# A fused decoder kernel: attention weights applied to an on-chip table of context times folded value weights, with the scans redistributed

### What is the reference?

```python
# selective scan: 256 channels, 16 states
dA  = exp(dt[..., None] * A)
dBu = (dt * u)[..., None] * Bm[:, :, None, :]
h_t = dA_t * h + dBu_t                      # over 256 steps
y   = einsum('lbin,bln->bli', h_seq, Cm) + u * D
x   = layernorm(x + (y * silu(gate)) @ out_proj_w.T)

# cross attention: 8 heads, 1024 keys, context width 96
sim  = einsum('hid,hjd->hij', q @ Wq, ctx @ Wk) * scale   # sharpened by 1.5 about its mean
attn = softmax(sim, axis=-1)
out  = einsum('hij,hjd->hid', attn, ctx @ Wv)
x    = layernorm(x + out @ Wout + bout)

# experts: sigmoid router, top 2 of 8, relu squared
x    = layernorm(x + moe(x))
```

### Which lines change?

The value table `vals` (keys by head by output column, 1024 x 8 x 128) is computed once from the context and the folded weight. `weigh` multiplies the exponentials, now as the stationary operand, 128 queries at a time, with a head's tile of this table, straight into `gb` in the layout of tokens by output columns. The copy to `g_t` and `weigh_values` are gone. The last output column of the table holds ones, so that it yields the sum of exponentials; the folded weight is shifted by its last column (`shifted_weights`), which the layer norm that follows cancels. VectorE reads `gb` once for a pair of heads. B and C rows are held for eight states at a time, and loaded in two halves of a sequence. The experts of a sequence run in slots 4 to 7 of the next iteration (before: 5, 6, 7 and slot 0 of the one after). The scans get other slots, and the statements of all engines another order.

```diff
-SCANS = [(4, None, None), (5, 6, None), (7, 8, 9), (10, 11, 12), (None, None, 13), (14, 15, None), (None, None, 0), (1, 2, 3)]
-DECAYS = [(5, None, None), (6, 7, None), (8, 9, 10), (11, 12, 13), (14, None, None), (15, None, None), (None, 0, 1), (2, 3, 4)]
+SCANS = [(4, None, None), (5, 6, 7), (8, 9, None), (10, 11, 12), (13, None, None), (14, 15, None), (None, None, 0), (1, 2, 3)]
+DECAYS = [(5, None, None), (6, 7, 8), (9, 10, None), (11, 12, 13), (14, None, None), (15, None, None), (None, 0, 1), (2, 3, 4)]
-EXPERT_SLOTS = (5, 6, 7, 0)
+EXPERT_SLOTS = (4, 5, 6, 7)
+HALF = N // 2
...
+            def rows_loaded(j, c):
+                s, k = slice(4 * c, 4 * c + 4), slice(4 * c % HALF, 4 * c % HALF + 4)
+                if due(past := N * j + 4 * c + 4 - HALF):
+                    sp.wait_ge(hc_ready, past)
+                sp.dma_start(b_all[:, k, :], bc_dram[s, :].partition_broadcast(128)).then_inc(bc_loaded[c], 16)
+                sp.dma_start(c_all[:, k, :], bc_dram[N + 4 * c:N + 4 * c + 4, :].partition_broadcast(128)) \
+                    .then_inc(bc_loaded[c], 16)
...
+            def first_values(k):
+                kt, half = k // 2, k % 2
+                if k >= 2:
+                    pe.wait_ge(vals_set, k - 1)
+                mm(st[half][:, :], ctx_t[:, 128 * kt:128 * kt + 128], wvo[:, 4 * half:4 * half + 4, :].rearrange("p h c -> p (h c)"),
+                   start=True, stop=True).then_inc(vals_full, 1)
...
             def weigh(g, h, c, pairs):
                 kt = CH * (h % 2) + c
                 pe.wait_ge(p_ready, CH * g + c + 1)
                 if kt == 0:
                     if due(pairs):
-                        pe.wait_ge(g_t_ready, pairs)
-                m = mm(gb[0:CD + 1, :], ctx_1[:, kt, :], p_t[:, kt, :, :].rearrange("p a q -> p (a q)"), start=kt == 0, stop=kt == KT - 1)
+                        pe.wait_ge(acc_added, pairs)
...
+                for a in range(2):
+                    for qt in range(QT):
+                        k = H * (QT * a + qt)
+                        m = mm(gb[:, k:k + H], p_t[:, kt, a, 128 * qt:128 * qt + 128], vals[:, kt, 2 * (h // 2) + a, :],
+                               start=kt == 0 and k == 0, stop=kt == KT - 1, skip_group_check=True)
                 if kt == KT - 1:
-                    m.then_inc(g_full, 1)
+                    m.then_inc(z_full, 1)
...
-            def weigh_values(i, g, h, hd, pairs):
...
-                for qt in range(QT):
-                    m = mm(mb[:, (H + 1) * qt:(H + 1) * qt + H + 1], g_t[:, ph % 2, 128 * qt:128 * qt + 128],
-                           wvo[:, ph, :], start=True, stop=True)
-                m.then_inc(z_full, 1)
...
+            def keep_values(k):
+                kt, half = k // 2, k % 2
+                act.wait_ge(vals_full, k + 1)
+                fn(vals[:, kt, 4 * half:4 * half + 4, 0:H - 1], st[half][:, :].rearrange("p (h c) -> p h c", h=4)[:, :, 0:H - 1],
+                   ACT.Copy).then_inc(vals_set, 1)
...
-                    if valid_head(g - 1) and hd % 2 == 0:
-                        act.wait_ge(g_full, pairs)
-                        fn(g_t[:, :, :], gb[0:CD + 1, :].rearrange("p (a q) -> p a q", a=2), ACT.Copy).then_inc(g_t_ready, 1)
...
+            def shifted_weights():
+                dve.wait_ge(others_loaded, OTHERS)
+                dve.wait_ge(consts_set, CONSTS)
+                v.tensor_tensor(vals[:, 0, :, 0:H - 1], wo[:, :, 0:H - 1], wo[:, :, H - 1:H].to_broadcast([128, HEADS, H - 1]), ALU.subtract) \
+                    .then_inc(wo_shifted, 1)
...
-                    if valid_head(g - 2):
-                        dve.wait_ge(z_full, g - 1)
-                        z = mb[:, 0:QT * (H + 1)].rearrange("p (q c) -> p q c", q=QT)
-                        v.reciprocal(rden[:, :], z[:, :, H]).then_inc(rden_ready, 1)
...
+                    if valid_head(g - 2) and h % 2 == 0:
+                        dve.wait_ge(z_full, pairs)
+                        z = gb[:, :].rearrange("p (a q c) -> p a q c", a=2, q=QT)
+                        v.reciprocal(rden[:, :, :], z[:, :, :, H - 1]).then_inc(rden_ready, 1)
...
+                        for qt in range(QT):
+                            v.scalar_tensor_tensor(acc[:, qt, 0:H - 1], z[:, 0, qt, 0:H - 1], rden[:, 0, qt:qt + 1],
+                                                   acc[:, qt, 0:H - 1], ALU.mult, ALU.add).then_inc(acc_half, 1)
+                        dve.wait_ge(acc_half, QT * pairs)
+                        for qt in range(QT):
+                            m = v.scalar_tensor_tensor(acc[:, qt, 0:H - 1], z[:, 1, qt, 0:H - 1], rden[:, 1, qt:qt + 1],
+                                                       acc[:, qt, 0:H - 1], ALU.mult, ALU.add)
+                        m.then_inc(acc_added, 1)
```

The order of VectorE in slot 6, where the scan's output is projected and added to the input, becomes (statements cut to their first line):

```diff
                     if valid(js) and h == 6:
                         ...
                         v.tensor_tensor(y[:, :, :], ysum[:, :, :], gate[:, :, :], ALU.mult).then_inc(y_ready, 1)
                     scan_part(0)
-                    if valid(js) and h == 6:
-                        dve.wait_ge(mb_full, back_base(js) + 1)
-                        ... res1, moments(0, js, res1)
                     read_part(0)
                     add_part(0)
                     row_max(g + LEAD, 0)
                     scan_part(1)
...
                     read_part(1)
                     add_part(1)
+                    if valid(js) and h == 6:
+                        dve.wait_ge(mb_full, back_base(js) + 1)
+                        ... res1, moments(0, js, res1)
...
+                    if valid(js) and h == 6:
+                        normalise(0, js, x1, res1)
                     scan_part(2)
```

More of the change, by code:

```diff
@@ L48, in valid_head, with at, value_parts @@
     return not isinstance(g, int) or 0 <= g < B * HEADS
+def at(i, k):
+    return isinstance(i, int) and i == k
+def value_parts(h):
+    return range(2 * KT * h // FIRST, 2 * KT * (h + 1) // FIRST)
 def due(count):
@@ L357, in iteration @@
                     sp.dma_start(x_t[:, :], d["x_t"][jn]).then_inc(x_t_loaded, 16)
+                if valid(jo):
+                    sp.wait_ge(normed[2], QT * (jo + 1))
+                    sp.dma_start(out_dram[jo], out_tok[:, :, :]).then_inc(out_stored, 16)
+                if valid(js):
+                    rows_loaded(js, 3)
                 if valid(jf):
+                    for c in range(4):
+                        if due(past := 32 * jf):
+                            sp.wait_ge(bc_loaded[c], past)
                     sp.wait_ge(xn_ready, jf + 1)
@@ L362, in iteration @@
                     sp.wait_ge(bc_stored, 16 * (jf + 1))
[L363 to L373, removed]
+                    for c in range(2):
+                        rows_loaded(jf, c)
             run_pipeline(sp, iteration, other_weights, before=-2)
@@ L389, in fold @@
                         m.then_inc(fold_full, 1)
+                pe.wait_ge(wo_shifted, 1)
                 for h in range(HEADS):
                     half = (sums, gaps)[h // 4]
-                    m = mm(half[0:CD, 128 * (h % 4):128 * (h % 4) + 128], wv_t[:, h, :], wo[:, h, :], start=True, stop=True)
+                    m = mm(half[0:CD, 128 * (h % 4):128 * (h % 4) + 128], wv_t[:, h, :], vals[:, 0, h, :], start=True, stop=True)
                     if h % 4 == 3:
@@ L531, in iteration @@
                     experts = valid(je) and h in EXPERT_SLOTS
+                    if valid(js) and h == 7:
+                        pe.wait_ge(normed[0], QT * (js + 1))
+                        pe.wait_ge(mb_drained, back_base(js) + 1)
+                        for qt in range(QT):
+                            m = nc.tensor.transpose(mb[:, 128 * qt:128 * qt + 128], x1[:, qt, :], ident[:, :])
+                        m.then_inc(mb_full, 1)
+                    if at(i, -1) and h < FIRST:
+                        for k in value_parts(h):
+                            first_values(k)
                     if valid_head(g - 1):
                         weigh(g - 1, (hd - 1) % HEADS, 2, pairs)
[L534 to L541, removed]
                     if valid(jf) and h == 3:
@@ L544, in iteration @@
                         pe.wait_ge(mb_drained, front_base(jf) + 3)
-                        values_read(g - 2)
                         mm(mb[0:G3, 0:L], group_mean[:, :], xd_sq[:, :], start=True, stop=True).then_inc(mb_full, 1)
+                    if valid_head(g):
+                        scores(g, hd, 0)
+                    if valid_head(g + 2):
+                        rows(g + 2)
+                    if valid_head(g + LEAD) and h == HEADS - 1:
+                        queries(i, g, h, nh)
                     if valid_head(g + LEAD) and h < HEADS - 1:
                         queries(i, g, h, nh)
[L549 to L557, removed]
                     if valid_head(g - 1):
                         weigh(g - 1, (hd - 1) % HEADS, 3, pairs)
+                    if valid_head(g + LEAD) and h < HEADS - 1:
```

(125 more changed lines are left out.)

275 lines of the change are left out of this document (98 added, 177 removed).

### What does the profiler show before the change?

One profiled execution on the slowest core, in us unless ns is written; L12 is line 12 of the kernel. 1 busy time (PEld: TensorE's weight loads), 2 busy tenths in 40 slices (PEclk: granted clock), 3 DMA queues, 4 the chain that ended last, 5 costly groups with the idle time before them and its releaser, 6 DMA issues.

```text
span 1481.7 us, 23254 instructions
## 1 busy us (share of the span) xinstructions
PE 1328.5 (90%) x5696; PEld 873.8 (59%) x5696; DVE 1284.5 (87%) x2990; ACT 1032.0 (70%) x2330; POOL 604.3 (41%) x517
## 2 busy tenths in 40 slices
PE   4137999999999999999999999999999999989996
PEld 3024656666575666666565666656566666657664
DVE  4989899999999999999999999999999999986333
ACT  4436777777877777686877777687777767765652
POOL 3644435344543444344444434345353524441000
PEclk9556999999999999999999999999999999999997
DMA  7030303021211203021210302021110302100000
GB/s 244 8 118 24 99 4 119 4 87 40 87 40 32 89 4 118 7 86 39 86 35 4 120 4 95 29 86 39 55 66 4 121 1 87 36 4 1 5 0 8
DMA packets 33875, 79.08 MB, mean 53 GB/s; under 512 B 4864, under 2 KB 16448, under 8 KB 33824
## 3 DMA queue, kind: packets, MB, share of 16 engines
q1 hardware_dynamic: 33376, 78.29, 16.1%
q10 hardware_dynamic: 448, 0.20, 0.1%
HBM read 75.86 MB, written 2.62 MB: 53 GB/s over the span
## 4 chain that ended last, share of the span: by engine, by line
PE 49%; DVE 27%; issue 10%; ACT 4%; DVEq 1%; ACTq 0%
PE gb L422 17%; DVE state L965 13%; DVE state L973 5%; PE st L412 5%; PE st L413 5%; PE st L414 5%; PE fb L476 3%; PE gaps L435 3%; PE sums L445 3%; DVE ysum L979 3%; PE mb L515 3%; DVE acc L1153 2%; PE mb L576 1%; DVE acc L1103 1%; PE fb L461 1%
## 5 line engine op out<-in xcount | busy, mean ns | idle before, releaser
L422 PE MATMUL gb<-p_t,ctx 128*97 128x512 f32 x1024 | 539.8, 609 | 0.0
L675 ACT ACTIVATE p_t<-st 128x512 f32<-128x512 f32 x512 | 305.0, 596 | 188.4 <-PE st L414 186.8
L965 DVE TENSOR_TENSOR_SCAN state<-da,db 128x512 f32<-128x512 f32 x256 | 396.8, 1550 | 13.1 <-POOL db L859 4.1
L412 PE MATMUL st<-q_hi,key_hi 97*128 97x512 f32 x512 | 368.2, 719 | 0.0
L873 POOL TENSOR_TENSOR q_lo<-q_all,q_hi 96x256 fp32r<-96x256 f32 x128 | 100.3, 784 | 606.6 <-ACT q_all L757 591.9
L859 POOL TENSOR_TENSOR db<-dtu,b_all 128x512 f32<-128x512 f32 x256 | 340.7, 1348 | 8.4 <-DVE state L965 8.3
L684 ACT ACTIVATE da<-dt,a_neg 128x256 f32<-128x256 f32 (+1 forms) x512 | 228.7, 505 | 18.1 <-POOL dt L901 12.6
L987 DVE CUSTOM_DVE_ANT_0 larger<-sums,w 128x512 f32<-128x512 f32 x256 | 175.8, 687 | 47.6 <-PE sums L445 41.7
L413 PE MATMUL st<-q_lo,key_hi 97*128 97x512 f32 x512 | 204.6, 400 | 0.0
L414 PE MATMUL st<-q_hi,key_lo 97*128 97x512 f32 x512 | 203.4, 397 | 0.0
L714 ACT ACTIVATE w<-gaps 128x512 f32<-128x512 f32 x256 | 154.1, 602 | 65.7 <-PE gaps L435 64.2
(11 more groups left out here) (147 smaller groups left out, 2005.0 us busy)
## 6 DMA issues: line engine op xcount, KB each, us to landing
b_all<-bc_rows SPq DMA_DIRECT2D x64, 512.0 KB, 3.9
c_all<-bc_rows SPq DMA_DIRECT2D x64, 512.0 KB, 5.9
x_t<-in_x_t SPq DMA_DIRECT2D x16, 128.0 KB, 2.1
x_tok<-in_x SPq DMA_DIRECT2D x16, 128.0 KB, 2.1
out<-out_tok SPq DMA_DIRECT2D x16, 128.0 KB, 4.7
w<-in_w SPq DMA_DIRECT2D x2, 512.0 KB, 6.9
p_t<-in_wq_t SPq DMA_DIRECT2D x1, 512.0 KB, 6.1
p_t<-in_wo SPq DMA_DIRECT2D x1, 512.0 KB, 7.4
```

Of the source, the lines that this page charges most:

```text
L412: mm(st[c % 2][:, :], key_hi[:, ks], hi, start=True, stop=False)
L422: m = mm(gb[0:CD + 1, :], ctx_1[:, kt, :], p_t[:, kt, :, :].rearrange("p a q -> p (a q)"), start=kt == 0, stop=kt == KT - 1)
L675: fn(p_t[:, CH * (h % 2) + c, :, :], st[c % 2][:, :].rearrange("p (a q) -> p a q", a=2), ACT.Exp).then_inc(p_ready, 1)
L965: v.tensor_tensor_scan(state[:, :], da[:, n % RING].rearrange("p c t -> p (c t)"), db[:, n % RING].rearrange("p c t -> p (c t)"), 0.0, ALU ...
```

### What were the times without the change?

| | before |
|---|---|
| median of 3 runs | 1483.93 us (1480.01 to 1484.29) |
| profiled execution, its own time | 1483.57 us |
| its span | 1481.7 us |
| mean granted TensorE clock | 0.948 |
| TensorE matmul busy | 1328.5 us (90%), x5696 |
| TensorE weight load busy | 873.8 us (59%) |
| VectorE busy | 1284.5 us (87%), x2990 |
| ScalarE busy | 1032.0 us (70%), x2330 |
| GpSimd busy | 604.3 us (41%) |
| chain that ended last | PE 49%, DVE 27%, issue 10%, ACT 4% |

### Did it help?

Run time went down by 5.3%.

The changed kernel took 1404.2 us (median of 4 runs, 1402.01 to 1407.09) beside 1483.37 us for the kernel before on the same chip: a ratio of 0.9471, 95% interval [0.9448, 0.9495], 79 us faster.

The account below looks back on a forecast made before the run. VectorE was taken as the bound, TensorE close behind. About 2.1 us a sequence, some 31 us over 15, gave 1484 - 31 = 1453 us; tail gain and table cost roughly cancel. Predicted: 1451 us, 8 in 10 between 1422 and 1482.

Parts of the forecast that it names:

- VectorE as the bound before: Steady part: VectorE, busy 85.21 of 91 us, sets the time, with TensorE (87.55 us counting overlapping records) close behind.
- VectorE's busy time (85.21 us in a stretch of 91) as fixed work: Steady part: savings of about 2.1 us a sequence were taken from 91 us, remaining instructions keeping their durations.
- one wait: VectorE ahead of res1: a wait of 1.4 us a sequence should be covered by work now placed ahead of it.
- The terms that were counted: VectorE: four reciprocals fewer (0.66 us) and the 1.4 us wait ahead of res1 covered, about 2.1 us a sequence.
- TensorE's relief: TensorE: about 2 us less work a sequence; perhaps a little lower time through small waits removed, given no size.
- VectorE and TensorE meeting at the bank gb: Mutual waits every second slot, 1 us in each of four slots, giving about 1510 us; slower by over 0.3%: chance 0.15.
- The new product's cost: TensorE: eight passes in 0.89 us against 0.83 before, loads hidden; 0.03 to 0.06 us more a tile, 1 to 2 a sequence.

### Why was the prediction right in direction and wrong in size?

**The main cause.** The change made the kernel 79 us faster (1483.4 to 1404.2), and 54 us of it goes away when GpSimd's products that hold VectorE's instructions are taken out of both kernels. VectorE's scans and GpSimd's products were in each other's way: a scan that starts while GpSimd runs a product of two SBUF tiles stands still until GpSimd is through, and takes 2.54 us instead of 1.22. With GpSimd's scan inputs filled with a constant instead of multiplied (one column still multiplied, all else in place), the kernel before fell by 68.3 us to 1414.9 and the changed one by 14.0 us to 1390.2. The new orders of the engines keep the scans and these products apart: in 840 steady us 54 of 159 scans were held before and 12 of 171 after, and the mean scan fell from 1550 to 1309 ns. The constant fill is also quicker than the product (0.52 against 1.35 us), so part of the 54 us may be GpSimd's own time. The traces show little of it: from 300 to 1250 us the other engines' idle time put down to GpSimd was 15.7 us in the kernel before and 13.8 with the fill, and none in the changed kernel with either.

**VectorE as the bound before: right in the main.** The prediction took VectorE as the bound and TensorE as close behind it. With the fill the kernel before spent 73.9 us less on its scans and became 68.3 us faster, with all of TensorE's work in place. So TensorE's removed product, the largest thing that the change removes by intent, did not hold the kernel at 1483 us. What that product alone was worth is not measured: cut to 8 of its 129 columns it still took 0.37 us of TensorE a head instead of 0.41, 5 us less in all, and the time stayed at 1482.6 us, a ratio of 1.0001 [0.9991, 1.001].

**The step that failed: VectorE's busy time (85.21 us in a stretch of 91) as fixed work.** The prediction subtracted from VectorE's busy time what the diff removes by count, 4 reciprocals and one wait, some 2.1 us a sequence and 31 us in all. It left the durations of what stays as they were. But the busy time contained standing time: 256 scans at 1550 ns where the undisturbed ones took 1227, 256 x 0.323 = 83 us. The page showed only the mean of 1550 ns; the timeline showed the spread of 1.22 to 2.56 us, with GpSimd's products beside every long one. A change that moves the statements of both engines changes this term, and the forecast had no term for it. It came out at 256 x (1550 - 1309) = 61.7 us of VectorE.

**The terms that were counted: near in size, their cause not shown.** The forecast was 2.1 us a sequence, 31 us in all, from four reciprocals fewer and one wait covered. (It put a sequence at 91 us; the traces have 84.3 us before and 78.6 after. The sum does not depend on it.) The two kernels with filled scan inputs differ by 24.7 us, 80.5 against 78.4 us a sequence in the steady part. The reciprocals gave 21.3 - 10.8 = 10.5 us (forecast 0.66 us a sequence, 10.6 in sixteen). The wait ahead of the first layer norm's sum fell from 23.8 to 8.9 us, 14.9 of the 21 us that were counted for it, but a new wait of 8.1 us stands right behind it, for the norm's scale from ScalarE. The two terms add up to 25.4 us, yet that wait and the one at the bank gb, next point, stand against them, and TensorE's relief stands beside them: with the fill in the kernel before, TensorE was busy in 789.5 of 800 us and VectorE in 741.6, so the 24.7 us may be TensorE's as well. The agreement is partly chance.

**VectorE and TensorE meeting at the bank gb: present, small.** The strongest case for slower was that the two engines wait for each other at the bank gb, and put 1 us on each of four slots. VectorE's wait for the pair's product ahead of its reciprocal grew from 21.2 to 44.6 us in all, 0.37 us for each of 64 pairs. TensorE's idle time ahead of the new product, which holds its wait for the freed bank, was 2.8 us in all.

**The new product's cost: right.** Eight passes of 128 columns with 128 x 128 weights start 0.11 us apart, 0.89 us a tile beside the 0.83 us worked out for two passes of 512 columns before, with four times the weight loads hidden. TensorE's busy time fell by 1328.5 - 1302.3 = 26.2 us, where about 2 us a sequence had been expected.

**TensorE's relief: given no size.** It did count in the end, because the bound moved: with 0.35 us a head put back on TensorE, 45 us in all, the changed kernel took 1438.9 us, 34.7 us more, with its scans as short as in the changed kernel (1315 against 1309 ns). The forecast called this the possible extra below its sum (shorter TensorE work removes small waits) but gave it no size. How much of the 79 us the relief made possible is not separated; in the kernel before, with TensorE's old product still in place, the shorter scans brought 68.3 us for 73.9 us of scan time.

**What stays open.** Which of the new places keeps GpSimd out of the scans. Moving GpSimd's subtraction q_lo back to the head of its slots in the changed kernel gave 1594.4 us and scans of 1766 ns. Moving it behind the products in the kernel before shortened the scans by 34 us but held other instructions (xn 475 to 2616 ns) and gave 1544.2 us. So that statement's place matters in both, yet is no recipe; the scans' slots and VectorE's order were not tried by themselves. The split of the remaining 24.7 us between VectorE's and TensorE's parts is not tested.

### What carries over to other kernels?

When VectorE is the bound and GpSimd works beside it, look at the spread of an instruction's duration, not only its mean: a group whose lone members take 1.23 us and whose mean is 1.55 has standing time in it, and a reordering can give it back or double it. Price it by letting GpSimd write its tile nearly without reading (a fill): that run gave 68 us before and 14 us after. The fill is quicker than the product too, so look at the waits for GpSimd beside it. Weigh a removed instruction by the engine that binds: work put back on TensorE cost 0.77 us for each us after the change, while the kernel before gained 68 us with all of TensorE's work in place. And read from the trace how much an edit really takes away: 8 columns instead of 129 left 0.37 of 0.41 us, and such a run says little about the whole product.

### What did the runs show of the hardware?

- Products of GpSimd issued back to back keep a waiting scan out for more than one of them. A scan that began 0.2 us before the second of three products ended waited for the third as well (2.54 us), and in the changed kernel with GpSimd's subtraction q_lo moved to the head of its slots held scans took up to 4.18 us.
- Short instructions with one SBUF input are held too: a tensor_scalar of 16 columns took 929 ns in the mean instead of 169 when the products fell on it (kernel before, with GpSimd's subtraction q_lo moved behind the products). The Trainium skill, "SBUF — State Buffer", "Who interferes with whom", counts tensor_scalar among the instructions that can take the shared pair through a 2-port mode when their operands allow it. This run agrees, with those 929 ns.
- GpSimd can be the one that waits. In the kernel before with q_lo moved, q_lo is recorded 0.24 us ahead of a scan, and yet the scan took 1.22 us and q_lo 1.97 instead of 0.73. VectorE's xn, which had waited for three products, was still running when q_lo started (recorded from 399.91 to 402.98 us, q_lo from 402.66), and the scan followed it at once.
- Fills of 511 columns did not hold a scan. Nine scans of the two kernels with filled scan inputs began inside a fill, and each took 1.23 us.
